# A two-layer graph network: limits in an array of their own, and first loads ahead of the branch

### What is the reference?

```python
h = relu(layernorm(x))                                # layer 0
neigh = segment_sum(h[src], dst)
x = x + ((1 + eps) * h + neigh) @ W0 + b0
h = relu(layernorm(x))                                # layer 1
msg = relu(concat([h[dst], h[src], edge_attr, u]) @ W1.T + b1)
agg = segment_sum(msg, dst)
x = x + relu(concat([h, agg, u]) @ W2.T + b2)
```

### What does the change do?

The thresholds and limits leave the large constants array and a one-row array and become one array of 98 rows, a row per half of 512 nodes, with the half's four thresholds, its four least and four most counts, and in the last row the number of edges. ScalarE's queue loads it first. The search is the same, but a row of the result now holds the four counts of one half. One matmul turns the first of each into a row for the starts; a second moves them up by one row, so that each half sees where the next begins, and the tests run with a half on each of 98 partitions. One matmul then counts the halves that passed everything, in place of a count of one of the tests.

Two kinds of loads move from the fast path to the block ahead of the flag: x of turns 0, 1 and 2, without a wait, and the edge numbers of turns 0 (SyncE) and 1 (ScalarE), behind a new semaphore on the starts. Their buffers move to the outer scope. On the general path SyncE waits for these loads.

```diff
+L_THR, L_LEAST, L_MOST, L_LAST = 0, 4, 8, 12
+L_COLS = 13
...
+        def load_pairs(eng, t):
+            for h in range(2):
+                at = window_start(eng, 2 * t + h)
+                eng.dma_start(PW[:, t, 2 * h:2 * h + 2, :],
+                              pairs[bass.ds(at, MAIN), :].rearrange("(c p) w -> p c w", p=P))\
+                   .then_inc(pair_in[t % PAIR_SLOTS], 16)
+                eng.dma_start(PW[REST * h:REST * (h + 1), t, 4, :], pairs[bass.ds(at + MAIN, REST), :])\
+                   .then_inc(pair_in[t % PAIR_SLOTS], 16)
...
             @block.sync
...
                 sp.dma_start(K[:, :], consts).then_inc(const_in, 16)
-                sp.dma_start(row[:, :], rows).then_inc(row_in, 16)
                 sp.dma_start(iota_n[:, :], iota.rearrange("(a e) -> a e", a=1).partition_broadcast(P))\
                   .then_inc(iota_in, 16)
+                for t in range(EARLY_X):
+                    sp.dma_start(XD[:, t, :, :], x_chunk[t]).then_inc(x_in[t], 16)
                 sp.wait_ge(iota_in, 16)
-                sp.wait_ge(row_in, 16)
+                sp.wait_ge(starts_ready, 1)
+                load_pairs(sp, 0)
...
             @block.scalar
             def _(act):
+                act.dma_start(L[:, :], limits).then_inc(limits_in, 16)
                 act.dma_start(A[:, :], dst_rows[0:SEARCH_ROWS, :]).then_inc(dst_in, 16)
...
+                act.wait_ge(starts_ready, 1)
+                load_pairs(act, 1)
...
             @block.tensor
...
-                for g in range(T_GROUPS):
-                    last = nc.tensor.matmul(ps[0][0:1, g * SEARCH_ROWS:(g + 1) * SEARCH_ROWS], before[:, g:g + 1],
-                                            ident[0:SEARCH_ROWS, 0:SEARCH_ROWS], start=True, stop=True)
-                last.then_inc(before_turned, 1)
+                nc.tensor.matmul(ps[0][0:1, 0:HALVES], before[:, 0:1], ident[0:SEARCH_ROWS, 0:SEARCH_ROWS], start=True,
+                                 stop=True)
+                nc.tensor.matmul(ps[1][0:HALVES, 0:1], ident[0:SEARCH_ROWS, 1:SEARCH_ROWS + 1], before[:, 0:1],
+                                 start=True, stop=True).then_inc(before_turned, 1)
...
             @block.vector
...
                 dve.wait_ge(last_in, 16)
-                dve.wait_ge(const_in, 16)
-                thr = K[0:SEARCH_ROWS, C_THR:C_THR + T_GROUPS]
+                dve.wait_ge(limits_in, 16)
+                thr = L[:, L_THR:L_THR + T_GROUPS]
...
+                dve.wait_ge(before_turned, 1)
+                nc.vector.tensor_copy(starts[:, :], ps[0][0:1, 0:HALVES]).then_inc(starts_ready, 1)
...
+                nc.vector.tensor_tensor(enough[:, :], reach[:, :], L[:, L_LEAST:L_LEAST + 4], ALU.is_ge).then_inc(tested, 1)
+                nc.vector.tensor_tensor(few[:, :], reach[:, :], L[:, L_MOST:L_MOST + 4], ALU.is_le).then_inc(tested, 1)
...
+                dve.wait_ge(good_counted, 1)
+                nc.vector.tensor_scalar(flag_i[:, :], ps[3][0:1, 0:1], float(SEARCH_ROWS) - 0.5, None, ALU.is_ge)
...
             def fast_sync(sp):
...
-                for t in range(3):
-                    load_pairs(t)
-                    load_x(t)
-                for t in range(3, AHEAD):
-                    load_pairs(t)
+                for t in range(2, AHEAD):
+                    load_pairs(sp, t)
```

More of the change, by code:

```diff
@@ L30 @@
 SEARCH_ROWS = 98
-THRESHOLDS = NB * CHUNKS
-T_GROUPS = THRESHOLDS // SEARCH_ROWS
 MARKS = [0, 176, 368, 400]
@@ L39 @@
 HALF_CHUNKS = HALF // P
+T_GROUPS = HALF_CHUNKS
 HALF_WINDOW = 320
@@ L46, with gnn_kernel @@
 OHT_COLS = 2 * REST
-AHEAD, PAIR_SLOTS = 6, 8
+AHEAD, PAIR_SLOTS, X_SLOTS = 6, 8, 4
+EARLY_X = 3
 assert MOST[0] <= P <= LEAST[1] and MOST[2] <= MAIN and MOST[3] <= HALF_WINDOW <= LEAST[2] + LEAST[3]
+assert HALVES == SEARCH_ROWS and EARLY_X < X_SLOTS
 assert LATE <= P and PAIR_SLOTS >= AHEAD + 2
 C_W1, C_W2, C_W0, C_ID = 0, 512, 896, 1024
[L53 to L59, removed]
+C_U, C_B0, C_B1, C_B2, C_EPS, C_PIDX = 1152, 1153, 1154, 1155, 1156, 1157
+C_COLS = 1158
+L_THR, L_LEAST, L_MOST, L_LAST = 0, 4, 8, 12
+L_COLS = 13
+def gnn_kernel(nc, x, pairs, dst, dst_last, eaT, consts, limits, iota, src_col, dst_col, dstf_col, out):
     h1_dram = nc.dram_tensor("h1_scratch", (ROWS, D), F32, kind="Internal").ap()
@@ L77, in gnn_kernel @@
         K = sb("consts_sb", [P, C_COLS])
-        row = sb("rows_sb", [1, R_COLS])
         iota_n = sb("iota_n", [P, SUPER])
@@ L85, in gnn_kernel @@
         starts = sb("starts", [1, HALVES], I32)
+        PW = sb("pair_windows", [P, NB, TILES, 4], I32)
+        rel = sb("rel", [P, NB, TILES])
+        XD = sb("XD", [P, X_SLOTS, CHUNKS, D])
         flag_i = sb("flag_i", [1, 1], I32)
@@ L95, in gnn_kernel, with window_start @@
         ps += [pw[:, 0:1024], pw[:, 1024:2048]]
+        pair_in = ring("pair_in", PAIR_SLOTS)
+        x_in = ring("x_in", X_SLOTS)
+        def window_start(eng, half):
+            return eng.value_load(starts[0:1, half:half + 1], min_val=0, max_val=E)
+        def load_pairs(eng, t):
[6 more added lines that the diff above has]
+                   .then_inc(pair_in[t % PAIR_SLOTS], 16)
         with ExitStack() as setup:
@@ L112, in gnn_kernel @@
             ones_col = ssb("ones_col", [P, 1])
[L113 to L117, removed]
+            L = ssb("limits_sb", [SEARCH_ROWS, L_COLS])
+            reach = ssb("reach", [SEARCH_ROWS, HALF_CHUNKS])
+            enough = ssb("enough", [SEARCH_ROWS, HALF_CHUNKS])
+            few = ssb("few", [SEARCH_ROWS, HALF_CHUNKS])
+            good = ssb("good", [SEARCH_ROWS, 1])
             eps1 = ssb("eps1", [P, 4])
@@ L122, in gnn_kernel @@
             const_in = sem("const_in")
-            row_in = sem("row_in")
+            limits_in = sem("limits_in")
             iota_in = sem("iota_in")
@@ L131, in gnn_kernel @@
             before_turned = sem("before_turned")
-            ok_ready = sem("ok_ready")
-            ok_counted = sem("ok_counted")
-            bound_link = sem("bound_link")
+            starts_ready = sem("starts_ready")
+            reach_ready = sem("reach_ready")
+            tested = sem("tested")
+            good_ready = sem("good_ready")
+            good_counted = sem("good_counted")
             c_made = sem("c_made")
@@ L169, in _ @@
             def _(pe):
[L170 to L173, removed]
                 pe.wait_ge(const_in, 16)
@@ L177, in _ @@
                 pe.wait_ge(before_ready, 1)
-                for g in range(T_GROUPS):
-                    last = nc.tensor.matmul(ps[0][0:1, g * SEARCH_ROWS:(g + 1) * SEARCH_ROWS], before[:, g:g + 1],
-                                            ident[0:SEARCH_ROWS, 0:SEARCH_ROWS], start=True, stop=True)
-                last.then_inc(before_turned, 1)
+                nc.tensor.matmul(ps[0][0:1, 0:HALVES], before[:, 0:1], ident[0:SEARCH_ROWS, 0:SEARCH_ROWS], start=True,
+                                 stop=True)
+                nc.tensor.matmul(ps[1][0:HALVES, 0:1], ident[0:SEARCH_ROWS, 1:SEARCH_ROWS + 1], before[:, 0:1],
+                                 start=True, stop=True).then_inc(before_turned, 1)
+                pe.wait_ge(good_ready, 1)
+                nc.tensor.matmul(ps[3][0:1, 0:1], good[:, :], ones_col[0:SEARCH_ROWS, :], start=True, stop=True)\
+                  .then_inc(good_counted, 1)
             @block.vector
@@ L186, in _ @@
                 nc.vector.memset(ones_col[:, :], 1.0).then_inc(memsets, 1)
-                nc.vector.memset(before_row[:, THRESHOLDS:], float(E)).then_inc(memsets, 1)
                 dve.wait_ge(last_in, 16)
-                dve.wait_ge(const_in, 16)
-                thr = K[0:SEARCH_ROWS, C_THR:C_THR + T_GROUPS]
+                dve.wait_ge(limits_in, 16)
+                thr = L[:, L_THR:L_THR + T_GROUPS]
                 nc.vector.tensor_tensor(
@@ L202, in _ @@
                 dve.wait_ge(order_link, 1)
-                nc.vector.tensor_reduce(ok[:, :], in_order[:, :], AX.X, ALU.min).then_inc(ok_ready, 1)
+                nc.vector.tensor_reduce(ok[:, :], in_order[:, :], AX.X, ALU.min)
+                dve.wait_ge(const_in, 16)
                 nc.vector.tensor_scalar(eps1[:, 0:1], K[:, C_EPS:C_EPS + 1], 1.0, None, ALU.add).then_inc(eps_link, 1)
@@ L226, in _ @@
                                                in1=partial[:, :], op0=ALU.mult, op1=ALU.add).then_inc(before_ready, 1)
+                dve.wait_ge(before_ready, 1)
+                nc.vector.tensor_scalar(reach[:, 0:3], before[:, 1:4], before[:, 0:1], None, ALU.subtract)\
+                  .then_inc(reach_ready, 1)
+                dve.wait_ge(before_turned, 1)
+                nc.vector.tensor_copy(starts[:, :], ps[0][0:1, 0:HALVES]).then_inc(starts_ready, 1)
+                nc.vector.scalar_tensor_tensor(out=reach[:, 3:4], in0=ps[1][0:HALVES, 0:1], scalar=L[:, L_LAST:L_LAST + 1],
+                                               in1=before[:, 0:1], op0=ALU.add, op1=ALU.subtract).then_inc(reach_ready, 1)
```

(35 more changed lines are left out.)

### What does the profiler show before the change?

The page is one execution under the profiler, slowest core; times in us unless marked ns, Lnnn a source line. Parts: engine busy times, 40 slices in busy tenths (PEclk is TensorE's granted clock), DMA queues, the critical chain, the costliest instruction groups (busy, mean ns, idle before and its releaser), DMA issues.

```text
span 1051.8 us, 16834 instructions
## 1 busy us (share of the span) xinstructions
PE 941.2 (89%) x4865; PEld 654.3 (62%) x4865; DVE 552.2 (53%) x1654; ACT 634.3 (60%) x1377; POOL 700.5 (67%) x743
## 2 busy tenths in 40 slices
PE   0389999999999999639999999999999999999997
PEld 0266666666666666426766666666666666667664
DVE  3599999999999999312222232222322232223221
ACT  0389999999999999704444444444434444444443
POOL 1677666666666662077777777777777777777760
PEclk9999999999999999859999999999999999999999
DMA  2568888888888886565777776777778777777772
GB/s 68 125 190 243 254 242 234 250 234 238 250 233 242 238 253 194 160 192 143 207 210 233 229 202 207 234 229 202 209 224 235 212 207 215 241 215 209 211 219 101
DMA packets 259630, 221.83 MB, mean 211 GB/s; under 512 B 66109, under 2 KB 229377, under 8 KB 259538
## 3 DMA queue, kind: packets, MB, share of 16 engines
q1 hardware_dynamic: 237170, 175.14, 56.7%
q0 software_dynamic: 22144, 45.40, 15.3%
q10 hardware_dynamic: 224, 0.20, 0.1%
HBM read 143.59 MB, written 77.07 MB: 210 GB/s over the span
## 4 chain that ended last, share of the span: by engine, by line
POOL 39%; PE 36%; issue 13%; ACT 7%; DMA 2%; DVE 0%; SPq 0%; POOLq 0%; ACTq 0%
POOL YG L444 20%; POOL YS L451 17%; PE ps L673 10%; PE ps L686 9%; ACT X1T L617 5%; PE pw L665 5%; PE ps L681 4%; PE ps L677 2%; POOL XG L432 2%; PE ps L727 2%; PE pw L745 1%; PE ps L722 1%; ACT H L592 1%; DMA YS<-h_scratch,pair_windows 1%; PE pw L773 1%
## 5 line engine op out<-in xcount | busy, mean ns | idle before, releaser
L432 POOL DMA_INDIRECT XG<-in_x_dram,pair_windows x245 | 244.6, 998 | 131.6 <-issue 62.3
L444 POOL DMA_INDIRECT YG<-h_scratch,pair_windows x245 | 234.2, 956 | 118.0 <-issue 74.4
L451 POOL DMA_INDIRECT YS<-h_scratch,pair_windows x196 | 205.0, 1046 | 59.7 <-issue 59.7
L561 DVE TENSOR_TENSOR XR<-ZR,XR 128x1024 f32<-128x1024 f32 x49 | 60.1, 1226 | 289.4 <-DMA XR<-x1t_scratch 259.6
L580 ACT ACTIVATE H<-XD,NMR,RX 128x128 f32<-128x128 f32 x392 | 164.1, 523 | 3.1 <-DVE NMR L487 3.1
L627 ACT ACTIVATE ZR<-ps,c_cols 128x1024 f32<-128x1024 f32 x49 | 54.6, 1114 | 166.5 <-PE ps L732 166.5
L592 ACT ACTIVATE H<-pw,NMR,RX 128x128 f32<-128x128 f32 x392 | 142.0, 474 | 1.1 <-DVE NMR L487 1.1
L673 PE MATMUL ps<-OH,HE 128*128 128x368 f32 (+1 forms) x392 | 125.4, 463 | 0.0
L727 PE MATMUL ps<-OH,M 128*128 128x368 f32 (+1 forms) x392 | 124.0, 459 | 0.0
L727 PEld LDWEIGHTS ps<-OH,M 128*128 128x128 f32 x392 | 74.5, 190 | 55.9 <-issue 23.4
L543 DVE TENSOR_SCALAR OHT<-DB,consts_sb 128x64 f32<-128x64 f32 x98 | 21.8, 273 | 160.2 <-DMA DB<-in_dst_dram 148.9
(11 more groups left out here) (93 smaller groups left out, 1586.6 us busy)
## 6 DMA issues: line engine op xcount, KB each, us to landing
XD<-in_x_dram SPq DMA_DIRECT2D x49, 512.0 KB, 4.4
x1t_scratch<-X1T SPq DMA_DIRECT2D x49, 512.0 KB
h_scratch<-H SPq DMA_DIRECT2D x49, 512.0 KB
YD<-h_scratch SPq DMA_DIRECT2D x49, 512.0 KB, 6.1
XR<-x1t_scratch SPq DMA_DIRECT2D x49, 512.0 KB
out_dram<-XR SPq DMA_DIRECT2D x49, 512.0 KB, 7.0
EA<-in_eaT_dram SPq DMA_DIRECT2D x98, 160.0 KB
XG<-in_x_dram,pair_windows POOLq DMA_INDIRECT x245
```

The lines of the kernel that those rows point to most:

```text
L432: nc.gpsimd.indirect_dma_start(out=XG[:, t % G_SLOTS, c, :], out_offset=None, in_=x, in_offset=bass.IndirectOffsetOnAxis(ap=PW[:, t, c, 0: ...
L444: nc.gpsimd.indirect_dma_start(out=YG[:, t % E_SLOTS, c, :], out_offset=None, in_=h1_dram, in_offset=bass.IndirectOffsetOnAxis(ap=PW[:, t, ...
L451: nc.gpsimd.indirect_dma_start(out=YS[:, t % E_SLOTS, c, :], out_offset=None, in_=h1_dram, in_offset=bass.IndirectOffsetOnAxis(ap=PW[:, t, ...
```

### How long did it take before?

| what | value |
|---|---|
| time, median of 3 | 1054.7 us (1051.91 to 1055.79) |
| profiled execution, time | 1053.85 us |
| its span | 1051.8 us |
| TensorE busy | 941.2 us, 89% |
| GpSimd busy | 700.5 us, 67% |
| ScalarE, VectorE busy | 634.3 us, 552.2 us |
| mean DMA rate | 211 GB/s |
| mean granted clock | 0.983 |

### What happened to the run time?

Change in run time: -0.46%.

The kernel went from 1054.09 us to 1048.91 us (medians of 10 runs each; 1051.8 to 1056.7 before, 1047.43 to 1051.98 after). The ratio is 0.9954 with a 95% interval of 0.9938 to 0.997, or 3.2 to 6.5 us less. The profiled execution took 1047.6 us with a span of 1045.5 us.

A forecast was written before the change was run, and what follows sets the result against it. The serial start was taken as the bound: main loops cannot begin before the edge search gives the window starts. Savings of 1.5 + 1.2 + 4.0 = 6.7 us gave 1048.0 us, with 1044 to 1051.5 us expected.

The forecast's parts named there:

- an earlier start as an end earlier by as much: Whole kernel: main loops wait for the window starts, so microseconds saved in the serial start come off the end in full.
- three terms of the sum: Serial start: search start 1.5 us, counts to starts 1.2 us, starts to first gather 4.0 us; together 6.7 us less.
- the early x: x tiles loaded ahead of the flag: claimed to save nothing themselves, because the gathers land after them.
- The search without the large constants: Search start: near 4 us instead of 6.38 us with limits in a small array; 2.5 us less 1.0 given back.
- the 1.0 us that the forecast gave back for the three x tiles: Search's row gathers: 1.5 MB of x, 7.5 us of traffic while the rows land, costs 1.0 of the 2.5 us.
- its way to a slower kernel: Search: x tiles hold row gathers back the whole 7.5 us, search wins nothing; +2.3 us, 1057 us; chance of slower 0.04.
- From the counts to the starts: From 17.41 to 19.73 us: four turns become two shorter ones, the copy of 392 numbers goes; 1.2 of 2.3 us saved.
- From the starts to the first gather: From 19.73 us to GpSimd's gather at 29.32 us: SyncE's 5.5 us part begins at once; 4.0 of 9.6 us saved.
- the meeting of the engines and the reading of the flag run beside the loads of the edge numbers: Between starts and first gather: remaining tests, barrier and flag overlap SyncE's 5.5 us of edge-number loading, so 4.0 us go.

### Why was the forecast right in sign and range, and too large by 1.5 us?

The forecast was 6.7 us less, 1048.0 us; measured were 1048.91 us at the median, 5.2 us less, with 3.2 to 6.5 us by the interval of the ratio. The main cause of the gain is the one named: the serial start became shorter. GpSimd's first gather of x begins 4.00 us earlier (25.32 in place of 29.32 us), and TensorE's first product 4.46 us earlier (37.43 in place of 41.89 us). The forecast took an earlier start as an end earlier by as much. In the traced executions the first pass, 387.3 us before and 387.2 us after, handed the lead on, and 3.6 us of it were left at the second pass's first step. That 4.46 us at the start became 5.2 us at the median fits the interval, but is not shown by itself: the second pass took 559.7 to 566.9 us in six profiled executions of kernels in which its code is the same, and with the first edge numbers loaded behind the flag again the first product came 2.62 us early and the median gained nothing.

That the total came within 1.5 us of the forecast is in part luck. The three terms of the sum brought 4.00 of their 6.7 us; 0.46 us came from the early x, for which nothing was forecast, and the last 0.7 us of the median is less than the spread of the second pass.

**The search without the large constants: 1.5 us forecast, nothing came.** The search did start 2.4 us earlier (4.01 in place of 6.38 us; the sum had 2.5 us, though its own figures, 6.38 and 4 us, give 2.4), but the compare on its gathered rows began at 14.84 us in place of 14.68 us. The step that failed is the 1.0 us that the forecast gave back for the three x tiles: they took back all of it. Their traffic kept the DMA engines full until about 13.5 us (279 to 296 GB/s from 8 to 12 us), and a gather took 6.2 us from issue to landing in place of 2.6 us. With x alone moved back behind the flag a gather took 2.7 us again and the compare began at 12.44 us, so x cost 2.4 us here. The forecast had this hold, at up to 7.5 us, as its way to a slower kernel. The Trainium skill says, on the page "DMA: Bandwidth & Descriptors", section "Queues, rings and completion order", that each DMA engine takes turns between the queues that have work, a whole packet at a time. The trace agrees in part: x came from SyncE's queue and the rows from GpSimd's, and a first burst of 48 of the rows' 192 packets moved between 10 and 12 us, while x still ran. But the turns were long: the first gather was issued at 5.70 us, nothing of it moved before 10 us, and in all four kernels with x early the compare began 1.2 to 1.4 us after SyncE's queue had run empty. How long such a turn is, no run here shows.

**From the counts to the starts: 1.2 us forecast, 1.13 us came.** Two short matmuls and one cast took 1.19 us (17.57 to 18.76 us) in place of the four turns, the copy and the cast in 2.32 us (17.41 to 19.73 us).

**From the starts to the first gather: 4.0 us forecast, 3.03 us came** (6.56 in place of 9.59 us). The failed step is that the meeting of the engines and the reading of the flag run beside the loads of the edge numbers. They come after them: the meeting waits for SyncE and ScalarE, whose last issue ends at 22.86 us, and GpSimd then needs 2.46 us to its gather, for the meeting, the flag and the branch. When SyncE issued both turns' edge numbers ahead of the flag, the gather moved with the end of its issue, from 25.32 to 29.15 us, 2.24 us behind it, though turn 0's numbers were issued within 0.4 us of the same time. With the early edge numbers taken away the gather came 7.87 us after the starts, so these loads are worth 1.3 us and the shorter tests, which let the flag come earlier, 1.7 us. Why the median of that kernel, 1053.71 us against 1053.33 us before, shows none of the 2.62 us by which its first product was early is open.

**The early x: nothing forecast for itself, 0.5 us came.** From the first gather to the first product pass 12.11 us in place of 12.57 us, and 12.93 us with x behind the flag. The difference lies in the landing of turn 0's last gather, 2.59 us from its issue to the use of its rows with x early, 3.04 us before and 3.40 us with x behind the flag, where x lands among the gathers. The forecast's reason for nothing was that the gathers land after x. They do, but x that is early is also out of the gathers' way. Against the 2.4 us that x costs in the search this is little: with x behind the flag the first product came at 35.80 us, 1.63 us before that of the changed kernel, and the median was 1045.55 us.

The sum as it came: -0.16 + 1.13 + 3.03 = 4.00 us at the first gather, and 0.46 us behind it.

### What carries over to other kernels?

A prefetch put ahead of a serial search is not free merely because its issuing engine is idle: look for small transfers that the path waits for while the prefetch drains, and start the prefetch behind them. Work that an engine issues ahead of a meeting of all engines delays the meeting by its issue time, so compare the issue time with what it saves behind the meeting. Judge a start-up change at the first product of the main loop, where 1 us can be read, and say apart what of it is seen in the total, which spreads by several.

### What was not expected of the hardware?

- The time from issue to landing of a 98-row gather rose from 2.6 to 6.2 us when another queue moved 1.5 MB. With the same gathers issued 1.94 us later the compare behind them began 0.4 to 0.9 us later than in three kernels with the early search; in all four it began 1.2 to 1.4 us after the other queue had run empty.
- SyncE's issue of three x tiles took 5.58 us while the earlier loads were in progress (2.15 to 7.73 us), and up to 6.78 us in the other kernels with x early; one issue of such a tile in the main loop shows 0.59 us.
- Between the last issue ahead of the meeting and the first gather of the other block lay 2.2 to 2.5 us in every kernel with early edge numbers, 0.77 us of it behind the read flag in which the trace shows GpSimd waiting for nothing.
